# Row sums and value products moved between the two transposes of the column maxima, three units on; next q one unit ahead of Wo; SBUF tensors regrouped

## What was changed

The row sums and the Wv products of unit v stand in slot 0 of unit v + 3, between the two transposes; the `weigh` that stood there comes behind the second one. Their division comes in slots 3 and 4 of that unit. The last unit's are made in slots 3 to 5 of the end. `acc` has two buffers. The next q is made at u0 % 4 == 1 (slots 6 and 8) and Wo at u0 % 4 == 2 (slot 6), which before were at 2 and at 1. q times Wk moves one slot forward. The context's last chunk is loaded into the buffers of the other groups, last of the five. Small tensors are named after the large ones, or all together ahead of them.

```diff
-        ctx_raw = sb("ctx_raw", [P, 8, D])
+        ctx_raw = sb("ctx_raw", [P, 6, D])
...
-        cmax = sb("cmax", [P, 4])
-        acc = sb("acc", [P, HQ])
+        acc = sb("acc", [P, 2, HQ])
         rinv = sb("rinv", [P, 4 * T])
         pcT = sb("pcT", [P, KT, HQ])
         attT = sb("attT", [P, H // 2, 2, T])
         ones = sb("ones", [P, T])
+        cmax = sb("cmax", [P, 4])
...
-            return u0 % 4 == 2 and u0 < NU - 2
+            return u0 % 4 == 1 and u0 < NU - 3
...
-            return u0 >= 5 and u0 % 4 == 1
+            return u0 >= 6 and u0 % 4 == 2
+
+
+
+        def divided(u0):
+            return 3 <= u0 <= NU + 1
...
-            k = 6 if g == 4 else 3 * (g % 2)
+            k = 3 * (g % 2)
...
-                if next_qk(u0) and c in (8, 11):
-                    take_qk(i + (u0 + 1) // 4, qk_half(u0), c // 11, (ps_x, ps_y))
+                if next_qk(u0) and c in (7, 10):
+                    take_qk(i + (u0 + 1) // 4, qk_half(u0), c // 10, (ps_x, ps_y))
...
-                if next_q(u0) and c == 6:
-                    take_xT(i + (u0 + 2) // 4)
-                if next_q(u0) and c == 8:
-                    take_q(i + (u0 + 2) // 4, ps_y)
+                if next_q(u0) and c == 7:
+                    take_xT(i + (u0 + 3) // 4)
+                if next_q(u0) and c == 9:
+                    take_q(i + (u0 + 3) // 4, ps_y)
...
                     if k == 1:
-                        wait(dve, sum_ps, i * 4 + v0)
+                        wait(dve, sum_ps, v0 - 1)
                         q = pex[0:wk, (at0 - 1) % NP_, :]
                     else:
                         dve.wait_ge(acc_done, i * 48 + (12 * v0 + k - 1))
-                        q = acc[0:wk, :]
-                    dve.tensor_tensor(acc[0:wk, :], q, p, ALU.add).then_inc(acc_done, 1)
+                        q = acc[0:wk, v0 % 2, :]
+                    dve.tensor_tensor(acc[0:wk, v0 % 2, :], q, p, ALU.add).then_inc(acc_done, 1)
+
+                def invert(v):
+                    dve.wait_ge(sum_ps, v + 1)
+                    wait(dve, att_ready, v)
+                    dve.reciprocal(rinv[:], ps_x[:, 0:4 * T]).then_inc(rinv_ready, 1)
+
+                def divide(v):
+                    dve.wait_ge(att_ps, v + 1)
+                    wait(dve, out_ps, v // 4)
+                    dve.wait_ge(rinv_ready, v + 1)
+                    dve.tensor_tensor(attT[:, 4 * (v % 2):4 * (v % 2) + 4, v // 2 % 2, :],
+                                      ps_y[:, 0:4 * T].rearrange("p (m q) -> p m q", m=4),
+                                      rinv[:].rearrange("p (m q) -> p m q", m=4), ALU.mult).then_inc(att_ready, 1)
+
+                def add_out(n):
+                    dve.wait_ge(out_ps, n + 1)
+                    dve.tensor_tensor(x1[:, n, :], ps_y[:, 0:D], x1[:, n, :], ALU.add).then_inc(out_ready, 1)
+                    dve.wait_ge(out_ready, n + 1)
+                    dve.bn_stats(stats[:, n, :], x1[:, n, :]).then_inc(x1_stats_ready, 1)
 
...
-                if finished(u0) and c == 4:
-                    dve.wait_ge(sum_ps, i * 4 + (u0 - 1))
-                    wait(dve, att_ready, i * 4 + (u0 - 2))
-                    dve.reciprocal(rinv[:], ps_x[:, 0:4 * T]).then_inc(rinv_ready, 1)
+                if divided(u0) and c == (3 if u0 <= NU else 0):
+                    invert(u0 - 3)
+                if u0 == NU + 1 and c == 4:
+                    invert(NU - 1)
                 if next_q(u0) and c == 2:
-                    dve.wait_ge(q_ps, i * 2 + 2 * ((u0 + 2) // 4))
-                    normalise(i + (u0 + 2) // 4)
-                if finished(u0) and c == 5:
-                    dve.wait_ge(att_ps, i * 4 + (u0 - 1))
-                    wait(dve, out_ps, i + (u0 - 2) // 4)
-                    dve.wait_ge(rinv_ready, i * 4 + (u0 - 1))
-                    dve.tensor_tensor(attT[:, 4 * (u0 % 2):4 * (u0 % 2) + 4, (u0 - 2) // 2 % 2, :],
-                                      ps_y[:, 0:4 * T].rearrange("p (m q) -> p m q", m=4),
-                                      rinv[:].rearrange("p (m q) -> p m q", m=4), ALU.mult).then_inc(att_ready, 1)
-                if has_out(u0) and c == 8:
-                    tile = bass.ds(i + (u0 - 5) // 4, 1)
-                    dve.wait_ge(out_ps, i + (u0 - 1) // 4)
-                    dve.tensor_tensor(x1[:, tile, :], ps_y[:, 0:D].unsqueeze(1), x1[:, tile, :], ALU.add
-                                      ).then_inc(out_ready, 1)
-                    dve.wait_ge(out_ready, i + (u0 - 1) // 4)
-                    dve.bn_stats(stats[:, tile, :], x1[:, tile, :]).then_inc(x1_stats_ready, 1)
-                if next_q(u0) and c == 8:
-                    take_q(i + (u0 + 2) // 4)
+                    dve.wait_ge(q_ps, i * 2 + 2 * ((u0 + 3) // 4))
+                    normalise(i + (u0 + 3) // 4)
+                if divided(u0) and c == (4 if u0 <= NU else 1):
+                    divide(u0 - 3)
+                if u0 == NU + 1 and c == 5:
+                    divide(NU - 1)
+                if has_out(u0) and c == 7:
+                    add_out((u0 - 6) // 4)
+                if u0 == NU + 1 and c == 8:
+                    add_out(NT - 1)
+                if next_q(u0) and c == 9:
+                    take_q(i + (u0 + 3) // 4)
...
+                def sums_and_values(v):
+
+                    pe.wait_ge(acc_done, 12 * v + 12)
+                    wait(pe, rinv_ready, v)
+                    wait(pe, att_ready, v)
+                    wait(pe, out_ready, v // 4)
+                    pe.wait_ge(qx_ready, min((v + 5) // 4 + 1, NT))
+                    pe.wait_ge(qy_ready, min((v + 5) // 4 + 1, NT))
+                    for o, cols in enumerate(even_odd(acc[:, v % 2, :])):
+                        last = pe.matmul(ps_x[T * o:T * o + T, 0:4 * T], ones[:], cols, start=True, stop=True)
+                    last.then_inc(sum_ps, 1)
+                    if v == 0:
+                        pe.wait_ge(wvo_in, 32)
+                    pe.wait_ge(pc0_ready, v + 1)
+                    pe.wait_ge(pc1_ready, v + 1)
+                    for m in range(4):
+                        for e in range(2):
+                            for t in range(KT):
+                                col = DH * (2 * (4 * (v % 2) + m) + e)
+                                last = pe.matmul(ps_y[DH * e:DH * e + DH, T * m:T * m + T], wv[:, t, col:col + DH],
+                                                 pcT[:, t, 4 * T * e + T * m:4 * T * e + T * m + T],
+                                                 start=t == 0, stop=t == KT - 1)
+                    last.then_inc(att_ps, 1)
+
+                def make_out():
+                    for m in range(H // 2):
+                        last = pe.matmul(ps_y[:, 0:D], attT[:, m].rearrange("p b q -> p (b q)"), wo[:, m, :],
+                                         start=m == 0, stop=m == H // 2 - 1)
+                    last.then_inc(out_ps, 1)
+
...
-                if finished(u0) and c < LAG - 1:
-                    weigh(u0 - 2, NC - LAG + c)
-                if finished(u0) and c == 1:
-                    weigh(u0 - 2, NC - 1)
+                if divided(u0) and c == 0:
+                    sums_and_values(u0 - 3)
+                if u0 < 3 and finished(u0) and c == 0:
+                    weigh(u0 - 2, NC - LAG)
                 if weighed(u0) and c == 0:
                     pe.wait_ge(cmax_ready, i * 4 + u0)
                     for j in range(4):
                         last = pe.transpose(ps_c[:, P * j:P * j + P], cmax[:, j:j + 1].to_broadcast([P, P]), ident[:])
                     last.then_inc(cmax_ps, 1)
-                if finished(u0) and c == 3:
-                    pe.wait_ge(acc_done, i * 48 + (12 * (u0 - 2) + 12))
-                    for o, cols in enumerate(even_odd(acc)):
-                        last = pe.matmul(ps_x[T * o:T * o + T, 0:4 * T], ones[:], cols, start=True, stop=True)
-                    last.then_inc(sum_ps, 1)
-                if finished(u0) and c == 3:
-                    if u0 == 2:
-                        pe.wait_ge(wvo_in, 32)
-                    pe.wait_ge(pc0_ready, i * 4 + (u0 - 1))
-                    pe.wait_ge(pc1_ready, i * 4 + (u0 - 1))
-                    for m in range(4):
-                        for e in range(2):
-                            for t in range(KT):
-                                col = DH * (2 * (4 * (u0 % 2) + m) + e)
-                                last = pe.matmul(ps_y[DH * e:DH * e + DH, T * m:T * m + T], wv[:, t, col:col + DH],
-                                                 pcT[:, t, 4 * T * e + T * m:4 * T * e + T * m + T],
-                                                 start=t == 0, stop=t == KT - 1)
-                    last.then_inc(att_ps, 1)
+                if finished(u0) and c < LAG - 1 and (u0 >= 3 or c > 0):
+                    weigh(u0 - 2, NC - LAG + c)
+                if finished(u0) and c == 1:
+                    weigh(u0 - 2, NC - 1)
```

(87 more changed lines are left out.)

## The program it belongs to

```python
x = x + _L0_xattn_ref(_layernorm(x), ctx_1024, Wq, Wk, Wv, Wo)
# q = x @ Wq; k = context @ Wk; v = context @ Wv
# scores = einsum('bhld,bhrd->bhlr', q, k) * 64 ** -0.5
# out = einsum('bhlr,bhrd->bhld', softmax(scores), v) @ Wo
x = x + _L0_attn_ref(_layernorm(x), qkv_w, qkv_b, out_w, out_b)
x = x + _L0_ffn_ref(_layernorm(x), gate_w, gate_bias, w1, w3, w2, sw1, sw3, sw2)
```

## Where the time went without the edit

| what | value |
|---|---|
| time, median of three runs (lowest, highest) | 1581.58 us (1580.75, 1582.59) |
| profiled execution: own time, span | 1580.66 us, 1578.8 us |
| PE, DVE, ACT, POOL busy | 98%, 76%, 65%, 58% of the span |
| 500 to 700 us: PE busy, granted clock | 200.00 of 200 us, 1.00 |
| 1290 to 1300 us (end of the stage): PE, DVE busy | 9.04, 10.00 us |
| L528 reduce of the maxima, one instance: start, time | 568.51 us, 0.69 us |
| L670 matmuls, 128x512, with ctxT_lo: mean of one | 389 ns |

### Its profile

One profiled execution on the slowest core, in us unless ns is written; L12 is line 12 of the kernel. 1 busy time (PEld: TensorE's weight loads), 2 busy tenths in 40 slices (PEclk: granted clock), 3 DMA queues, 4 the chain that ended last, 5 costly groups with the idle time before them and its releaser, 6 DMA issues. The chain is left out here.

```text
span 1578.8 us, 25627 instructions
## 1 busy us (share of the span) xinstructions
PE 1544.0 (98%) x8912; PEld 1266.4 (80%) x8912; DVE 1198.2 (76%) x1777; ACT 1030.0 (65%) x1746; POOL 911.7 (58%) x590
## 2 busy tenths in 40 slices
PE   7899999999999999999999999999999999789999
PEld 6788888888888888888888888888888876568888
DVE  4778787878788887878787778777878897775555
ACT  4767766776677766766777667666776766653332
POOL 2756665666566666666666656566666655841220
PEclk9999999999999999999999999999999999999999
DMA  6202020201111111111111111111111101101110
GB/s 216 77 22 68 18 72 11 68 23 53 37 44 38 52 37 53 37 53 37 43 48 43 47 43 48 43 47 43 48 43 47 48 1 37 43 22 40 40 40 27
DMA packets 61925, 73.03 MB, mean 46 GB/s; under 512 B 4080, under 2 KB 60656, under 8 KB 61808
## 3 DMA queue, kind: packets, MB, share of 16 engines
q1 hardware_dynamic: 61808, 71.53, 14.8%
HBM read 70.47 MB, written 1.05 MB: 45 GB/s over the span
## 5 line engine op out<-in xcount | busy, mean ns | idle before, releaser
L310 POOL TENSOR_TENSOR pT_lo<-pex,pT_hi 128x512 fp32r<-128x512 f32 (+1 forms) x416 | 565.6, 1361 | 460.9 <-ACT pT_hi L403 457.5
L397 ACT ACTIVATE sT<-ps_s 128x512 f32<-128x512 f32 x416 | 247.6, 595 | 369.2 <-DVE smax L557 311.8
L557 DVE TENSOR_TENSOR smax<-ps_s,smax 128x512 f32<-128x512 f32 (+1 forms) x352 | 241.4, 686 | 164.9 <-PE ps_s L670 160.2
L514 DVE TENSOR_TENSOR acc<-acc,pex 128x512 f32<-128x512 f32 (+1 forms) x352 | 343.1, 975 | 0.2
L670 PE MATMUL ps_s<-qk_hi,ctxT_hi 128*128 128x512 f32 x832 | 333.1, 400 | 3.2 <-ACT sT L397 2.2
L691 PE MATMUL ps_o<-pT_hi,ctx_hi 128*128 128x512 f32 x832 | 332.1, 399 | 3.0 <-POOL pT_lo L310 2.9
L670 PE MATMUL ps_s<-qk_lo,ctxT_hi 128*128 128x512 f32 x832 | 324.6, 390 | 0.0
L670 PE MATMUL ps_s<-qk_hi,ctxT_lo 128*128 128x512 f32 x832 | 324.0, 389 | 0.0
L691 PE MATMUL ps_o<-pT_lo,ctx_hi 128*128 128x512 f32 x768 | 299.5, 390 | 0.0
L691 PE MATMUL ps_o<-pT_hi,ctx_lo 128*128 128x512 f32 x768 | 299.4, 390 | 0.0
L546 DVE TENSOR_TENSOR pex<-sT,ps_m 128x512 f32<-128x512 f32 x416 | 281.0, 676 | 19.7 <-PE ps_m L711 14.6
(11 more groups left out here) (180 smaller groups left out, 1884.3 us busy)
## 6 DMA issues: line engine op xcount, KB each, us to landing
ctxT_raw<-in_ctxT_dram SPq DMA_DIRECT2D x64, 416.0 KB, 4.1
ctx_raw<-in_ctx_dram SPq DMA_DIRECT2D x64, 384.0 KB, 3.7
w_raw<-in_experts_dram SPq DMA_DIRECT2D x10, 768.0 KB, 4.8
ctx_raw<-in_tail_dram SPq DMA_DIRECT2D x16, 128.0 KB, 4.4
wq<-in_Wq_dram SPq DMA_DIRECT2D x2, 512.0 KB, 6.5
wkT<-in_WkT_dram SPq DMA_DIRECT2D x2, 512.0 KB, 7.4
ctx_raw<-in_tail_dram SPq DMA_DIRECT2D x16, 64.0 KB, 4.4
wv<-in_Wv_dram SPq DMA_DIRECT2D x1, 1024.0 KB, 7.0
```

The lines of the kernel that those rows point to most:

```text
L310: pool.tensor_tensor(pT_lo[0:w, m0 % NH_, :], pex[0:w, m0 % NP_, :], pT_hi[0:w, m0 % NH_, :].bitcast(F32), ALU.subtract).then_inc(lo_done, 1)
L397: act.activation(sT[:, c, :], ps_s[:, BANK[c], :], ACT.Copy).then_inc(s_ready, 1)
L514: dve.tensor_tensor(acc[0:wk, :], q, p, ALU.add).then_inc(acc_done, 1)
L557: dve.tensor_tensor(smax[0:w, :], ps_s[0:w, BANK[c], :], before, ALU.max).then_inc(max_done, 1)
```

## Timing with the edit

Slower: a run takes 1.4% more time than it did.

| | before | after |
|---|---|---|
| time, median of four runs (lowest, highest) | 1581.16 us (1580.50, 1582.59) | 1602.85 us (1601.48, 1605.64) |
| ratio, 95% interval | | 1.0141 [1.0129, 1.0153] |
| profiled execution: own time, span | 1580.66 us, 1578.8 us | 1602.47 us, 1600.7 us |
| distance from the first of the 32 groups of maxima's transposes to the last | 1254.35 us | 1278.49 us |
| from that last group to the last matmul | 280.79 us | 278.27 us |

The change is slower by 21.7 us, and all of it arises inside the cross-attention. The transposes of the maxima mark the units. From one group to the next the kernel before took 41.10, 41.50, 40.28 and 40.28 us in units u0 % 4 = 1, 2, 3, 0; after the change it is 44.40, 41.01, 41.22 and 40.24 us, the same within 0.03 us in each of the six full cycles from unit 5 to unit 28.

What follows compares the result with a forecast made beforehand. The prediction took TensorE to bound the cross-attention. From 1581.6 us it took 8 for merging the short blocks and 1.5 for the experts, with the stage's end unchanged: about 1572 us, range 1566 to 1579.

Steps and rivals of the forecast that it cites:

- only what shortens TensorE's own sequence counts: Cross-attention: TensorE, without a gap from 500 to 700 us and with almost no waits, was taken as the bound.
- have about 0.3 us less before TensorE needs them, of several: Cross-attention, low parts of the first chunk: their margin of several us was to shrink by about 0.3 us.
- TensorE is busy without a gap, so only its sequence counts: Cross-attention: TensorE busy from 500 to 700 us at full clock, so only shortening its own sequence was to gain time.
- Swapping q and Wo moves work and removes none: Cross-attention units: exchanging the places of the next q and Wo was to move work between units, removing none.
- The gain of one block: Cross-attention: one block for three leaves one return to long matmuls; 0.24 to 0.26 us less a unit, 7.5 to 10 over 31.
- The end of the stage: End of the cross-attention, said to be bound by VectorE: time taken as unchanged.
- The experts: Experts' 512-column matmuls, 400 ns against 389 in the scores: regrouping tensors gives 0 to 4 us over 480, estimated 1.5.
- The way to the other side: Cross-attention: later `weigh` and q in odd units make low parts late, 0.97 us in 31 units, 1603 us; slower, chance 0.09.

## Review

### Why the prediction was wrong

**The outcome.** About 1572 us was forecast, 1566 to 1579, and 1602.85 us was measured. The main cause is that the 1.56 us of row sums and Wv products left slot 3 of a unit, where they let the other engines catch up, for slot 0, where they hold back the last weighs of the old unit and the scores of chunks 1 to 3. From chunk 2 on each unit then reaches VectorE, ScalarE and GpSimd 1.7 us late (VectorE's copy of ps_o at 7.81 us into the unit, not 6.12). In odd units that meets VectorE's block of three subtractions for the context's last chunk, and the low parts of chunk 5 are done at 25.60 us where TensorE wants them at 24.2. With the sums put back into slot 3 (with a second buffer for the copies of ps_o, which that needs, and half of Wo's rows left out to make room) the kernel took 1589.2 us, against 1603.5 for the changed kernel with the same place of the reciprocal, slot 4. So this is two thirds of the loss. With the sums left in slot 0 and only VectorE's block moved from slot 5 to slot 9 the kernel took 1573.7: the lateness harms only where it meets the block.

**The step that failed** was this: that "only what shortens TensorE's own sequence counts", with the new waits for low parts put at nothing in the sum because those of the first chunk "have about 0.3 us less before TensorE needs them, of several". For chunk 0 that is right: in unit 13 its low parts were done 3.9 us ahead of their first matmul before and 3.6 after. But no other chunk was looked at. The needed question was when chunks 4 to 7 arrive in an odd unit, where the other engines have their heaviest work. Their margin there was not several microseconds: the low parts of chunk 5 were done 0.3 us ahead of what TensorE would have needed without the product with Wo in slot 7, and with Wo alone moved to slot 10 the old kernel lost 4.4 us, in waits for the low parts of chunk 7. The change made the low parts of chunk 5 1.9 us later and, by moving Wo to another unit, their deadline 3.3 us earlier. In place of 8 us gained in this stage, TensorE's waits for low parts rose from 2.9 to 12.9 us, and its waits for the copied transposes of x from 0.6 to 8.6 us.

**"TensorE is busy without a gap, so only its sequence counts"** was right as a reading and wrong as a bound. That 200 us show no gap says that nobody is late; it does not say how much earlier than needed the others are. The margin lay in the rows of VectorE and GpSimd: the last low parts' end against the matmul that reads them.

**"Swapping q and Wo moves work and removes none"** was wrong by its effect: with the next q back in the even units the kernel took 1598.2 us, 4.7 less. In the odd unit ScalarE copies the transposes of x up to 1.2 us too late. That wait hangs on VectorE's block: in all it stayed at 8.4 us with the sums put back into slot 3, and fell to 0.6 with the block in slot 9. By which chain of waits, the runs leave open.

**The gain of one block** was put at 0.24 to 0.26 us a unit and perhaps 0.09 more. It is 0.10 us, the term of the sum that was mis-sized: with VectorE's block moved to slot 9 and no engine late, the units without q and Wo take 40.18 us against 40.28 before. One block does save the returns to long matmuls, but the entry from the transposes into the sums costs 0.53 us where the transposes alone took 0.35, and the second transposes take 0.41 where they took 0.36. Over 31 units that is 3 us, not 8. The end of the stage, put at unchanged, took 0.7 us more from the last transposes of the maxima to the last product with Wo (35.76 and 36.45 us).

**The experts** gained as forecast in kind and a little more in size. The distance between their matmuls of 512 columns, in mean over some 450, fell from 0.2337 to 0.2278 us, in 480 of them 2.8 us where 1.5 was estimated within 0 to 4. All six profiled kernels with the tensors regrouped have 0.2278 to 0.2281, and the two with the old placing 0.2337 and 0.2338. The regrouping was not run alone, so it is likely but not shown that the placing is the cause, and what in it matters stays open.

**The way to the other side** was named, with a chance of 0.09: low parts late through the later `weigh` and through q in the odd units, at 1603 us. The mechanism is in part the measured one; that the number is too is luck. Its price was 0.97 us in each of 31 units, and measured are stalls in the odd units alone, in two kinds, together about 3 us in the units with q (for low parts and for the copied transposes) and 1 us in the others (for low parts and, ahead of the next unit's first transposes, for VectorE's last maximum).

**The reason that looked best in the two traces** was refuted. After the change VectorE stands idle for 1.97 us ahead of its block, waiting for ScalarE to split the context's last chunk. It looked as if the reciprocal, one slot earlier than before, had delayed that split. With the reciprocal back in slot 4 that wait fell from 30.9 to 2.3 us in all and the kernel took 1603.5 us; with ScalarE's split one slot earlier it took 1600.2. The block's end follows GpSimd's subtraction, 0.28 or 0.29 us behind it, and GpSimd is late with the unit.

### What to carry to other kernels

A short piece of work on the bounding engine is also a pause for all the others; before it is moved, work out, for the heaviest stretch behind it, when each buffer is filled and when the bounding engine reads it, because an engine without a gap does not tell how near the others are. Where VectorE subtractions of SBUF from SBUF stand beside GpSimd work, it pays to try them where no read of the bounding engine follows within a few slots: moving such a block of 3 us by four slots was worth 29 us in the changed kernel here. An idle time that ends on the engine under suspicion is not its cause until filling it has been tried.

### What the runs showed of the hardware

A VectorE subtraction of 32 x 256 with both inputs in SBUF took 0.42 us by itself, 1.40 or 1.41 us beside a GpSimd subtraction in each of 15 odd units after the change, and 2.09 or 2.10 us beside a longer one, with ScalarE's split one slot earlier. In the three instances read it or its neighbour in the block ended 0.28 or 0.29 us behind the GpSimd subtraction beside it.

A pass from transposes on 128 x 128 tiles into the row sums on 128 x 64 tiles took 0.53 us from the first start to the first start, where the same transposes ahead of a 512-column matmul took 0.35. So four short groups put side by side saved here 0.10 us a unit, not the 0.24 that the returns to long matmuls had cost.

Matmuls of 512 columns follow each other every 0.227 to 0.228 us in the scores of all eight profiled kernels. In the experts of the kernel before, with the old placing of tensors, the distance is 0.2337 us, and 0.2278 after the change, with a granted clock of 1.00 from 1440 to 1560 us in both.
